# An RGCN kernel: message sums on GpSimd, low part and residual on VectorE, bias by matmul, steps reordered

**Trace summary.** The page is one execution under the profiler, slowest core; times in us unless marked ns, Lnnn a source line. Parts: engine busy times, 40 slices in busy tenths (PEclk is TensorE's granted clock), DMA queues, the critical chain, the costliest instruction groups (busy, mean ns, idle before and its releaser), DMA issues. The chain is left out here.

```text
span 3466.0 us, 78922 instructions
## 1 busy us (share of the span) xinstructions
PE 2727.4 (79%) x16136; PEld 2236.2 (65%) x16381; DVE 3041.8 (88%) x6149; ACT 2040.0 (59%) x4215; POOL 2237.0 (65%) x2502
## 2 busy tenths in 40 slices
PE   0488888888888888877777777787787786888886
PEld 0377776677766667766666666666665665777776
DVE  6799999999999999978999999899999995666665
ACT  0366666666666666655555555555555554565564
POOL 7255555555555555556666666666666665888886
PEclk9999999999999999999999999999999998999999
DMA  0344444444444444444555555555555544555554
GB/s 18 105 146 146 145 146 146 146 146 146 145 145 145 145 146 147 147 139 139 161 153 161 152 157 151 152 157 152 159 155 152 161 149 148 182 178 178 181 182 128
DMA packets 298896, 514.61 MB, mean 148 GB/s; under 512 B 44509, under 2 KB 198360, under 8 KB 298865
## 3 DMA queue, kind: packets, MB, share of 16 engines
q1 hardware_dynamic: 248688, 414.45, 38.3%
q0 software_dynamic: 50176, 99.82, 10.6%
HBM read 310.31 MB, written 207.03 MB: 149 GB/s over the span
## 5 line engine op out<-in xcount | busy, mean ns | idle before, releaser
L903 ACT ACTIVATE hn<-x_sb,nnmr,nrstd 128x256 f32 (+1 forms) x784 | 407.2, 590 | 686.3 <-DVE nnmr L796 684.4
L845 DVE TENSOR_SCALAR carried<-rows,dcols,last_part 128x128 f32 (+1 forms) x392 | 707.0, 1804 | 33.4 <-PE banks L1029 16.8
L810 DVE TENSOR_TENSOR prod<-banks,h_scaled 128x1024 f32<-128x1024 f32 x392 | 477.0, 1217 | 85.3 <-issue 47.4
L672 POOL TENSOR_TENSOR o1T_lo<-o1T,o1T_hi 128x512 fp32r<-128x512 f32 x392 | 494.8, 1288 | 11.4 <-ACT o1T L917 8.0
L998 PE MATMUL banks<-hT_hi,root_hi 128*128 128x512 f32 x784 | 305.4, 471 | 219.7 <-DVE hT_lo L825 219.7
L818 DVE TENSOR_REDUCE msg<-prod 128x256 f32<-128x1024 f32 x392 | 467.1, 1192 | 0.2 <-DVE prod L810 0.2
L664 POOL DMA_INDIRECT xe<-in_x,idx_src x196 | 193.2, 986 | 297.0 <-ACT he L929 266.1
L681 POOL TENSOR_TENSOR x_sb<-out,x_sb 128x512 f32 (+1 forms) x196 | 251.3, 1282 | 192.3 <-ACT out L966 190.6
L1012 PE MATMUL banks<-root_hi,o1T_hi 128*128 128x256 f32 x1568 | 327.3, 331 | 12.5 <-issue 1.1
L998 PEld LDWEIGHTS banks<-hT_hi,root_hi 128*128 128x128 f32 x784 | 135.7, 193 | 264.5 <-issue 254.2
L1020 PE MATMUL banks<-w_parts,onehot 128*128 128x512 bf16 x686 | 216.8, 386 | 113.5 <-DVE onehot L839 103.5
(11 more groups left out here) (178 smaller groups left out, 7440.2 us busy)
## 6 DMA issues: line engine op xcount, KB each, us to landing
x_sb<-in_x SPq DMA_DIRECT2D x196, 512.0 KB, 4.5
out<-x_sb SPq DMA_DIRECT2D x196, 512.0 KB
rows<-edge_rows SPq DMA_DIRECT2D x196, 256.0 KB
sum<-sums SPq DMA_DIRECT2D x196, 256.0 KB
p_src<-psrc_out SPq DMA_DIRECT2D x98, 256.0 KB, 2.2
psrc_in<-p_src SPq DMA_DIRECT2D x98, 256.0 KB
s1d<-sum SPq DMA_DIRECT2D x98, 256.0 KB, 3.0
s2d<-sum SPq DMA_DIRECT2D x98, 256.0 KB
```

Source lines behind the costliest of these rows:

```text
L672: nc.gpsimd.tensor_tensor(o1T_lo[:, m, :, :].rearrange("f q p -> f (q p)"), o1T[:, m, :, :].rearrange("f q p -> f (q p)"), o1T_hi[:, m, :, ...
L810: V.tensor_tensor(prod[:, :].rearrange("p (b o i) -> p b o i", o=DB, i=DB), psum[3][:, :].rearrange("p (b o i) -> p b o i", o=DB, i=DB), h ...
L845: V.tensor_scalar(carried[:, u, :], dst_row, dcols[:, u:u + 1], last_part[:, :], ALU.is_equal, ALU.mult)
L903: last = A(hn[:, q, :], x_n[:, q, :], ACT.Relu, scale=nrstd[:, q:q + 1], bias=nnmr[:, q:q + 1])
```

**Timings so far.**

| | before |
|---|---|
| measured time, median | 3460.75 us |
| span of the profiled execution | 3466.0 us |
| busy PE / DVE / ACT / POOL | 2727.4 / 3041.8 / 2040.0 / 2237.0 us |
| 300 to 1550 us (layer 1): PE / DVE / ACT / POOL busy | 1089.66 / 1193.60 / 846.96 / 718.73 us |
| 1650 to 2900 us (layer 2): PE / DVE / ACT / POOL busy | 966.56 / 1155.58 / 697.89 / 834.55 us |
| steps in 600 to 1400 us, in 1800 to 2600 us | 56, 59 |

**Computes.**

```python
h = relu(layernorm(x))                      # x: [100000, 256]; 25000 edges, 16 relations
# rgcn_layer(x, src, dst, edge_type, W, root, bias):
out = x @ root + bias
for r in range(16):                         # mean over the edges of relation r, block-diagonal W[r]
    mask = (edge_type == r)
    s = segment_sum(x[src] * mask[:, None], dst)
    cnt = segment_sum(mask, dst)
    out += einsum('nbi,bio->nbo', (s / maximum(cnt, 1)[:, None]).reshape(N, 64, 4), W[r])
# two layers with a relu between them, and the residual
return x + rgcn_layer(relu(rgcn_layer(h, ..., W1, root1, bias1)), ..., W2, root2, bias2)
```

**Modification.** The sums over a block's four inputs leave VectorE: `prod` gets two buffers and another order, and GpSimd adds halves in two instructions (`message`). `o1T_lo` and the whole residual go from GpSimd and ScalarE to VectorE. Bias one enters by a matmul, so that one ScalarE instruction of 1024 columns saves `o1T_hi`. One `bn_stats` takes two rows that are interleaved by its access pattern, with no `bn_aggr`; the third loop has this too. `carried` is made by a form with two tensor operands. The order of each engine's step changes. The diff is cut to its core.

```diff
...
+                def message(g, u):
+
+                    waits(pool, "pool", (prod_done, 2 * g + u + 1), (msg_ready, 2 * g + u))
+                    nc.gpsimd.tensor_tensor(half[:, :], prod[:, u, 0:2 * D], prod[:, u, 2 * D:4 * D],
+                                            op=ALU.add).then_inc(half_ready, 1)
+
+                    waits(pool, "pool", (half_ready, 2 * g + u + 1), (agg_done, 2 * g - 1 + u))
+                    nc.gpsimd.tensor_tensor(msg[:, u, :], half[:, 0:D], half[:, D:2 * D], op=ALU.add).then_inc(msg_ready, 1)
 
...
                 def step1(g):
+                    message(g, 0)
                     if next_edges(g):
                         source_indices(g + 1)
 
                         waits(pool, "pool", (source_ready, g + 2), (he_ready, g + 1))
                         gather_x()
-                    low_parts(g)
 
                     waits(pool, "pool", (table_scattered, 32 * g))
                     nc.gpsimd.tensor_copy(idx_out[:, :], out_col[:, bass.ds(2 * g, 2)]).then_inc(idx_ready, 1)
...
-                    residual(g)
+                    message(g, 1)
...
                 def step2(g):
                     ahead = not isinstance(g, int) or g + 1 < GROUPS
+                    message(g, 0)
                     if ahead:
                         gather_sum1(g + 1)
-                    low_parts(g)
                     if not isinstance(g, int) or g + 2 < GROUPS:
                         read_table(g + 2)
-                    residual(g)
                     if ahead:
                         add_sum1(g + 1)
+                    message(g, 1)
...
+                    for q in range(0, Q, 2):
+                        last = V.bn_stats(nbn[:, q:q + 2, :].rearrange("p q s -> p (q s)"),
+                                          x_n[:, q:q + 2, :].rearrange("p q d -> p d q"))
                     last.then_inc(nstats_ready, 1)
...
...
+                    V.bn_stats(ebn[:, :, :].rearrange("p u s -> p (u s)"),
+                               xe[:, :, :].rearrange("p u d -> p d u")).then_inc(estats_ready, 1)
...
-                    h = h_scaled[:, u, :].rearrange("p (b i) -> p b i", i=DB)
-
-                    waits(dve, "dve", (wexp_done, 2 * g + u + 1), (h_ready, g + 1), (msg_ready, 2 * g + u))
-                    V.tensor_tensor(prod[:, :].rearrange("p (b o i) -> p b o i", o=DB, i=DB),
-                                    psum[3][:, :].rearrange("p (b o i) -> p b o i", o=DB, i=DB),
-                                    h.unsqueeze(2).broadcast_to([P, B, DB, DB]), op=ALU.mult).then_inc(prod_done, 1)
-
-                def message(g, u):
-
-
-                    waits(dve, "dve", (prod_done, 2 * g + u + 1), (agg_done, 2 * g))
-                    V.tensor_reduce(out=msg[:, u, :], in_=prod[:, :].rearrange("p (n i) -> p n i", i=DB),
-                                    axis=AX.X, op=ALU.add).then_inc(msg_ready, 1)
+                    h = h_scaled[:, u, :].rearrange("p (b i) -> p i b", i=DB)
+
+                    waits(dve, "dve", (wexp_done, 2 * g + u + 1), (h_ready, g + 1), (half_ready, 2 * g - 1 + u))
+                    V.tensor_tensor(prod[:, u, :].rearrange("p (i b o) -> p i b o", o=DB, i=DB),
+                                    psum[3][:, :].rearrange("p (i b o) -> p i b o", o=DB, i=DB),
+                                    h.unsqueeze(3).broadcast_to([P, DB, B, DB]), op=ALU.mult).then_inc(prod_done, 1)
+
+                def o1_low_part(g):
+
+                    waits(dve, "dve", (o1_hi_ready, g + 1), (mm2_done, 2 * g))
+                    V.scalar_tensor_tensor(out=o1T_lo[:, :, :, :].rearrange("f k q p -> f (k q p)"), in0=psum[1][:, :], scalar=0.0,
+                                           in1=o1T_hi[:, :, :, :].bitcast(F32).rearrange("f k q p -> f (k q p)"),
+                                           op0=ALU.max, op1=ALU.subtract).then_inc(o1_lo_ready, 1)
...
-                    V.tensor_scalar(carried[:, u, :], dst_row, dcols[:, u:u + 1], last_part[:, :], ALU.is_equal, ALU.mult)
+                    V.scalar_tensor_tensor(out=carried[:, u, :], in0=dst_row, scalar=dcols[:, u:u + 1],
+                                           in1=last_part[:, :].broadcast_to([P, P]), op0=ALU.is_equal, op1=ALU.mult)
...
                 def step(g, layer):
                     known = isinstance(g, int)
-                    if not known or g + 2 < GROUPS:
+                    more = not known or g + 2 < GROUPS
+                    product(g, 0)
+                    if more:
                         node_stats(g + 2)
                     dst_masks(g, 0)
-                    product(g, 0)
                     dst_masks(g, 1)
-                    if not known or g + 2 < GROUPS:
-                        node_root(g + 2, between=(g, 0))
-                    else:
-                        message(g, 0)
+                    if more:
+                        node_root(g + 2)
+                    if layer == 1 and next_edges(g):
+                        edge_stats(g + 1)
+                    o1_low_part(g)
                     if not known or g + 1 < GROUPS:
                         low_part(g + 1)
                     if layer == 1 and next_edges(g):
-                        edge_stats(g + 1)
+                        edge_root(g + 1)
                     product(g, 1)
                     if not known or g + 1 < GROUPS:
                         relation_mask(g + 1)
-                    if layer == 1 and next_edges(g):
-                        edge_root(g + 1, between=(g, 1))
-                    else:
-                        message(g, 1)
-
-                    waits(dve, "dve", (mm2_done, 2 * g + 1))
-                    x_g = slot(g)[:, 0:2, :].rearrange("p q d -> p (q d)")
-                    V.tensor_tensor(x_g, OUT[0][:, :], x_g, op=ALU.add).then_inc(res_ready, 1)
+
+                    waits(dve, "dve", (mm2_done, 2 * g + 2))
+                    x_g = slot(g).rearrange("p q d -> p (q d)")
+                    V.tensor_tensor(x_g, psum[2][:, :], x_g, op=ALU.add).then_inc(res_ready, 1)
...
-                def save_o1(g, m):
-
-                    waits(act, "act", (mm1_done, 2 * g + m + 1), (mm2_done, 2 * g), (o1_lo_ready, 2 * g))
-                    for o, ready in ((o1T_hi, o1_hi_ready), (o1T, o1_ready)):
-                        A(o[:, m, :, :].rearrange("f q p -> f (q p)"), P1[m][:, :], ACT.Relu,
-                          bias=bias1_col[:, m:m + 1]).then_inc(ready, 1)
+                def save_o1(g):
+
+                    waits(act, "act", (mm1_done, g + 1), (mm2_done, 2 * g), (o1_lo_ready, g))
+                    A(o1T_hi[:, :, :, :].rearrange("f k q p -> f (k q p)"), psum[1][:, :], ACT.Relu).then_inc(o1_hi_ready, 1)
...
+                def scale_h(n, layer):
+
+                    waits(act, "act", (he_ready, n + 1) if layer == 1 else (hl1_ready, n - PAIRS + 1),
+                          (cols_read, n + 1), (prod_done, 2 * n))
                     for u in range(2):
                         last = A(h_scaled[:, u, :], he[:, u, :], ACT.Relu, scale=icols[:, u:u + 1])
                     last.then_inc(h_ready, 1)
+
+                def step(g, layer):
+                    known = isinstance(g, int)
+                    if known and g == PAIRS:
+                        scale_h(g, 2)
                     if sums_left(g):
+                        save_sums(g - 1, 0)
                         save_sums(g - 1, 1)
-                    save_o1(g, 1)
                     if not known or g + 2 < GROUPS:
                         node_std(g + 2)
+                    save_o1(g)
+                    if not known or g + 1 < GROUPS:
+                        save_hT(g + 1)
+                    if layer == 1 and next_edges(g):
+                        edge_std(g + 1)
+                    if not known or g + 2 < GROUPS:
+                        node_norm(g + 2)
                     if layer == 1:
 
                         waits(act, "act", (eT_done, g + 1), (eP_done, g))
                         A(hTe[:, :, :, :].rearrange("f u k p -> f (u k p)"), P1[0][:, :], ACT.Copy).then_inc(hTe_ready, 1)
-                    if not known or g + 1 < GROUPS:
-                        save_hT(g + 1)
-                    if not known or g + 2 < GROUPS:
-                        node_norm(g + 2)
-                    if layer == 1 and next_edges(g):
-                        edge_std(g + 1)
-                    if layer == 1:
+                        if next_edges(g):
+                            edge_norm(g + 1)
+                            scale_h(g + 1, 1)
 
                         waits(act, "act", (eP_done, g + 1), (psrc_stored, 16 * g))
                         A(psrc_out[:, :, :].rearrange("p u d -> p (u d)"), P1[1][:, :], ACT.Copy).then_inc(psrc_ready, 1)
-
-                    waits(act, "act", (mm2_done, 2 * g + 2), (res1_ready, g))
-                    A(out1[:, :], OUT[1][:, :], ACT.Copy).then_inc(out1_saved, 1)
+                    elif not known or g + 1 < GROUPS:
```

(134 more changed lines are left out.)

1 line of the change is left out of this document (removed).

**After the run.** Run time went up by 20.5%.

The changed kernel takes 4171.11 us in the median of six runs (4144.99 to 4182.46); the kernel before took 3456.99 us beside it. The ratio is 1.205, with a 95% interval of 1.203 to 1.2075: slower by 714 us. Slower was forecast, but the range ended at 4010 us.

What follows compares the result with a forecast made beforehand. The prediction took a chain closed by GpSimd's order as the bound: 98 x 1.8 us in layer 1 plus 98 x 2.8 us in layer 2, some 450 us more, less a little for shorter landings, giving 3880 us (3700 to 4010).

Steps and rivals of the forecast that it cites:

- The reading that VectorE's busy share was no bound: Whole kernel: VectorE looks like the bound, but much of its busy time is waiting, as with `carried`, averaging 1804 ns.
- Layer 2: Layer 2 step: gathers, unfilled landing, table reads, `he`, scaling, `prod` and message chain to about 16.5 us against 13.6.
- the messages of both tiles stand in the chain: Layer 2 step: `message` of both tiles lies in the gather-to-gather chain, with 2.4 us entered for `message`.
- Layer 1: Layer 1 step: gather of `xe` waits behind `message(g, 0)` and the first `prod`, giving about 16 us against 14.3.
- shorter landings: Gather landings: less traffic per microsecond may shorten them, so a little is taken off the some 450 us sum.
- the landing of `xe`: Layer 1 chain: landing 2.7 us after the second gather, 3.6 us from its issue.
- the way from the end of `o1T_lo` to the end of the next step's first `prod`: Layer 1 chain's last part, summed from VectorE's instructions alone: 5.9 us with `prod`.
- That `carried` would no longer be held: VectorE, each step: about 2.9 us of `carried`, held while GpSimd computes `o1T_lo`, goes away.
- The third loop: Loop after the two layers: hardly changes.
- The other side: Landings hide behind TensorE, which bounds steps at 13.3 and 12 us; about 3200 us; faster by over 0.3% given 0.12.

**Why the forecast had the direction right and the size wrong.**

**The main cause.** The change put a message add, which waits for the step's first `prod`, ahead of the indirect gathers in GpSimd's list. GpSimd runs its list in order, so the gathers of the next pair started only behind that `prod`, their landing could no longer hide, and the next `prod` waited for what they brought. With nothing but the gathers moved ahead of that add, the kernel took 3435.0 us instead of 4171.11: 736 us, more than the 714 us that the change had lost. The length of the adds counts only because they stand on this chain. Cut to a few columns but left in their place they gave back 437 us, and the kernel still took 3734.03 us (one run), 276 us over the kernel before; at full length behind the gathers nothing was lost. The Trainium skill says the same in "DMA: Bandwidth & Descriptors", section "Rules for kernel authors": issue a DMA early, compute, and wait for it late. The trace agrees, with those 736 us.

**The reading that VectorE's busy share was no bound: right.** Its busy time fell from 3041.8 to 2333.7 us and the kernel grew by a fifth. Even with the gathers in front, when VectorE was rid of the sums and 83% busy from 300 to 1200 us instead of 96%, both layers took what they took before (14.46 us a step in layer 1).

**Layer 2: right.** The forecast added up gathers, an unfilled landing of 4.4 us, table reads, `he`, scaling, `prod` and message to 16.5 us a step, 98 x 2.8 us = 274 us more; as they are written its terms add up to 16.7. Layer 2 grew by 297.6 us to 16.73 us a step, and the unfilled landing was 4.3 us in the mean. That the messages of both tiles stand in the chain was not so: in the step of the trace the second tile's adds ran beside the scaling and `prod`. The sum held only one message, as the chain does.

**Layer 1: the chain right, its length too small.** This is the step that failed. The forecast was 3880 us, in a range up to 4010, and 4171.11 us were measured, 291 us more. For layer 1 it had 16 us a step and 98 x 1.8 = 176 us more than before; 18.63 us a step were measured, and the layer grew by 400.9 us. That is 225 us of the miss; the rest is mostly 24 us in layer 2 and about 30 us that the forecast took off for shorter landings. Of the sum of layer 1 the terms as written add up to 16.3 and not 16, and two of them were wrong. First the landing of `xe`: the 3.6 us of the kernel before were used, and it was 4.7 us, 1.1 more. Second the way from the end of `o1T_lo` to the end of the next step's first `prod`. The forecast added up VectorE's instructions on it, 5.9 us with `prod`; the way ran over TensorE. Between its wait for `o1T_lo` and the matmuls that expand the relation weights for that `prod`, TensorE's list holds transposes, the low part's matmuls and the projection of the edges' sources. In one step of the trace:

```profile
1198.37 1.21 DVE L798 SCALAR_TENSOR_TENSOR o1T_lo<-banks,o1T_hi 128x1024 fp32r<-128x1024 f32 x1
1199.88 0.63 PE L1046 MATMUL banks<-ident,he 128*128 128x128 f32 x4 [3.21 <-DVE o1T_lo L798]
...
1204.86 0.59 PE L1005 MATMUL banks<-w_parts,onehot 128*128 128x512 bf16 x2
1205.78 1.23 DVE L791 TENSOR_TENSOR prod<-banks,h_scaled 128x1024 f32<-128x1024 f32 x1 [1.76 <-PE banks L1005]
```

From 1199.58 to 1207.01 us are 7.4 us, and VectorE sat idle for the last 1.76 us before `prod`. Over 75 steps from 400 to 1800 us the way took 7.0 us in the mean, from 6.2 to 8.7. Part of it is TensorE's clock. TensorE had waited 3.21 us for `o1T_lo`; of what followed, 1200.26 to 1202.20 us ran at a mean granted clock of 0.54 of 2.4 GHz and the next 2.9 us at 0.72 (windows of the changed kernel: busy us of PE, PEld, DVE, ACT, POOL with instructions, the granted clock, DMA share, GB/s):

```profile
1200.26:1202.20 1.94, 1.94 (x12) 1.85 (x11) 1.63 (x4) 1.94 (x5) 0.00 (x0) 0.54 0.00 0
1202.20:1205.10 2.90, 2.90 (x12) 2.05 (x11) 1.82 (x5) 1.23 (x3) 2.04 (x2) 0.72 0.00 0
```

So TensorE was for part of the time at 1.2 GHz, exactly on the chain, though not in each step: in the next one, after a wait of 2.71 us, the clock was 1.00. The Trainium skill, "TensorE: Matmul & The Clock Gate", section "Part 1: The HAM clock gate", has these two levels and says that the lower one comes with idleness. The trace agrees, with the 0.54 behind a wait of 3.21 us. That this lay on the chain was tested: with ten matmuls of zeros in that wait the clock from 300 to 1200 us was 1.00, the way took 6.2 us in every step from 400 to 1800 us, and the kernel took 103 us less in the median, 0.87 us a step of layer 1 in the profiled executions. Of the 2.6 us missed in a step, 1.1 are the landing, 0.8 to 0.9 the clock, 0.3 the way over TensorE at full clock (6.2 us instead of 5.9) and 0.3 the rounding of the sum. Why the landing grew stays open. The forecast said that less traffic might shorten the landings and took something off for it: for `sum_in` the median did fall, from 5.1 to 4.7 us, but for `xe` that went the wrong way.

**That `carried` would no longer be held: half right.** The forecast counted 2.9 us a step of held `carried` as gone. In the changed kernel it fell from 1804 to 468 ns, but with the gathers in front it was 1406 ns again in layer 1, in its new form, because GpSimd's adds then ran beside it; one of 2.06 us ended 0.16 us after the GpSimd add. The form of the instruction did not free it; where GpSimd works did. The Trainium skill, "SBUF — State Buffer", section "SBUF: two separate sides", says that a VectorE instruction with two SBUF inputs and a GpSimd instruction that reads SBUF exclude each other for their whole length. The trace agrees in the end of the held instruction, 0.16 us behind the add; that it had started 0.60 us ahead of the add, while a gather was being issued, is not explained by this.

**The third loop: as forecast, hardly changed.** It got 15.1 us shorter. With the gathers in front it was 15.5 us shorter, most of the 17.6 us between that profiled execution and the one before the change.

**The other side.** The forecast gave 0.12 to a faster kernel, at about 3200 us, should the landings hide behind TensorE. With the gathers in front VectorE no longer waited for `xe`, and the idle time at the landing of layer 2 was 1.30 us in one step of the trace, where it had been 2.04; but the layers stopped at their old length, 14.46 and 13.7 us a step, and not at the 13.3 and 12 us that TensorE was to set (13 and 11 us where the forecast first speaks of it). What bounds them then, the held `carried` or something else, was not run down.

**What to carry to other kernels.**

An engine that issues gathers and also computes has one list: ask of each instruction ahead of a gather what it waits for, since that wait becomes part of the gather's latency. When work is moved off a busy engine, write down the loop that the new order closes (this step's product, message, gather, landing, statistics, next product) and add it up before counting saved instructions, with every engine whose list the loop passes through: here TensorE's matmuls ahead of the next product and not VectorE's instructions set the last part. Add to such a sum what a longer wait brings with it, here TensorE's lower clock behind the wait, 0.9 us a step.

**What the runs showed of the hardware that was not expected.**

- The gather of `xe` landed later though the core moved fewer bytes per microsecond: 4.7 us in the median at 113 GB/s, against 3.6 us at 146 GB/s before and 3.5 us with the gathers in front. In the changed kernel the 512 KB load of `x_sb` goes out 0.47 us ahead of the first gather (1210.04 against 1210.51 us); that the two get in each other's way is an argument, not shown.
- Ten extra matmuls of zeros a step of layer 1 made the kernel 103 us faster, and the way from `o1T_lo` to the end of `prod` then took 6.19 to 6.22 us in 78 steps, where it had varied from 6.18 to 8.72 us.
- An add of 256 columns on GpSimd takes 0.76 us where one of 512 takes 1.29, and a dependent one starts 0.2 to 0.4 us later; from the end of `prod` the two adds of a message came to 2.5 us in one step of layer 1 and 2.7 us in one of layer 2, where 2.5 and 2.4 were forecast.
